# x of tile 1 loaded in halves on both queues, h_hi of tiles 0 and 1 straight from x, block 0 ahead of the packed rows

## The chip, the cores and the metric

One Trainium2 chip; the kernel runs on 8 cores at once, each with its own rows of the result. The time is device microseconds of the slowest core. Cores don't talk to each other.

## What is computed

Two graph layers over 3327 nodes with 512 features, `adj` (3327 x 3327, about 1% of it set, values 0.05 to 1, and its diagonal set):

```
h = relu(layernorm(x));   x = x + adj @ (h @ W) + bias
h = relu(layernorm(x));   x = x + A @ h
```

A is an attention factor, a softmax over those entries of a node's row where `adj` is exactly 1, and the node itself. If no off-diagonal entry of `adj` is 1, each row attends to itself alone and the second layer adds h. The kernel counts ones in `adj` while it works and keeps a general path for the case that it finds any; with these inputs it finds none, and that path isn't taken.

## The kernel before

**Work of a core.** A core owns R = 416 rows. It computes g = (adj rows) @ h, transposed: 512 features on four PSUM banks g_acc[c] of 128 features x 416 rows, summed over 26 node tiles of 128. Then g @ W, the residual and the second layer, for row blocks of 128, 128, 128 and 32; the last is packed as four parts of 128 columns over 128 partitions ("packed rows").

**Precision.** Each float32 operand is split into a high and a low float16 half. Per tile and bank there are three matmuls: h_hi by a_hi (L552), h_hi by a_lo (L553), h_lo by a_hi (L556); 12 of 416 columns a tile.

**Steps.** STEPS and LOADS group the tiles: eight steps of one tile (tile = step), then nine of two (step 8 is tiles 8 and 9, step 9 is 10 and 11, and so on to step 16). Nothing is scheduled at run time: each engine's instructions are written out in order, and semaphores connect them.

- SP issues the loads: half of x of tile 0 (L241), half of adjacency tile 0 (L245), x of tile 1 and 2 (L249), adjacency 1 (L253), then x and adjacency in turn. ScalarE's queue has the other halves of tile 0.
- VectorE, per step s: x_spread (bn_stats of x, L419) and x_variances (the aggregate, L425) for later steps, adj_low (a_lo, L432), h_low (h_lo, L452). LEAD = 3 says how far ahead the statistics run: in step s those of all steps that start within 3 tiles behind the last of s. So step 1 makes those of 3 and 4, step 5 those of 8, step 7 those of 9, step 8 those of 10. Order in a step: adj_low(s), first bn_stats, h_low(s), the other bn_stats, the aggregates.
- GpSimd, per step: `scales` from mean and variance: turn (L287), rstd (L289), line (L292). From step 11 on it also splits the weights.
- ScalarE, per step: adj_high (a_hi, L381), make_h per tile (h32 = relu(x * scale + bias) into one of four PSUM banks, L360), h_high (a copy of h32 to float16, L372); in steps 9, 10, 11, 13 and 14 a count of ones (L351). Tile 0 is different: h_hi comes straight from x (L390), and VectorE makes h32 itself (first_h, L438, and first_h_low, L444).
- TensorE: 16 warm-up matmuls (L561), then for each step all L552 and L553 of the step in pairs, then all L556.

Buffers: eight tile slots for h and a (RING), four banks for h32 (H_RING); make_h(t) waits for h_lo of tile t - 4.

**Rows.** After the last step: g_hi (ScalarE, L403), g_lo (VectorE, L520), and on TensorE: high products of block 0 (L587, L588), the 48 small matmuls of the packed rows (L604), low products of block 0 (L593), high of block 1, the spread matmul (L612, joins the packed rows' statistics; waits for spread_parts of VectorE, L529), low of block 1, block 2. VectorE handles the packed rows (L525 to L529), then block 0 (L503, L509, L510), and so on; SP stores all blocks (L277, L281).

Of the kernel before, what the change touches and what calls it, by code (L numbers as in the profile page):

```python
# [128 lines left out]
def own_rows(nc, dram, own, psum, stored, flag_made, ctx):  # L129

    with ExitStack() as buffers:
# [83 lines left out]
        first_h_made = sem("first_h_made")  # L215
# [139 lines left out]
        def act_tiles(act):  # L355
# [6 lines left out]

            def ring_free(t, n):
# [20 lines left out]
            load_first_x(act, 1)  # L384
# [21 lines left out]
        def act_rows(act):  # L406
            act.wait_ge(act_counted, len(CHUNKS) - 2)
            nc.scalar.activation(sign[:, 0, 0:1], ones[:], ACT.Copy).then_inc(act_warm, 1)
            act.wait_ge(act_warm, 1)
            for b in range(LAST):  # L410
                if b + 1 < LAST:
                    count_ones(act, LATE_COUNTS[b + 1])
                act.wait_ge(mean_turned, len(STEPS) + b + 1)
                nc.scalar.activation(h2_acc[b], x1[:, b, :], ACT.Relu, bias=minus_mean[:, b:b + 1]).then_inc(h2_made, 1)

        def dve_tiles(dve):
            def x_spread(t):
                dve.wait_ge(x_in[LOAD_OF[t]], 16 if t > 0 else 16 * len(HALF_COLS))
                nc.vector.bn_stats(bn6[:, t, 0, :], x[:, t, :]).then_inc(spread_done, 1)  # L419
# [16 lines left out]
            def first_h():  # L436
                dve.wait_ge(stat_done, 1)
                nc.vector.tensor_scalar(h32[0], x[:, 0, :], mv[:, 0, 0:1], line[:, 0, 0:1], ALU.subtract, ALU.mult  # L438
                                        ).then_inc(first_h_made, 1)

            def first_h_low():
                dve.wait_ge(h_hi_made, 1)
                dve.wait_ge(first_h_made, 1)
                nc.vector.scalar_tensor_tensor(out=h_lo[:, 0, :], in0=h32[0], scalar=0.0, in1=h_hi[:, 0, :],  # L444
                                               op0=ALU.max, op1=ALU.subtract).then_inc(h_lo_made, 1)

            def h_low(s):
# [3 lines left out]
                dve.wait_ge(h_made, t + n - 1)  # L451
# [23 lines left out]
            first_h()  # L475
            x_spread(2)
            first_h_low()
            x_variances(2)
            spread_steps = 3
            for s in range(1, len(STEPS)):  # L480
                last = sum(STEPS[s]) - 1
                ahead = [q for q in range(spread_steps, len(STEPS)) if STEPS[q][0] <= last + LEAD]
                spread_steps += len(ahead)
                tiles = [t for q in ahead for t in range(STEPS[q][0], sum(STEPS[q]))]
                adj_low(s)
                for t in tiles[:1]:
                    x_spread(t)
                h_low(s)
                for t in tiles[1:]:
                    x_spread(t)  # L490
                for q in ahead:
                    x_variances(q)

        def dve_rows(dve):
# [28 lines left out]
            dve.wait_ge(bias_added, len(BLOCKS))  # L523
            dve.wait_ge(last_done, 1)
# [7 lines left out]
            row_variances(0)  # L532
# [16 lines left out]
        def pe_products(pe):  # L549
            def times_high(t, c):  # L550
                hi = h_hi[:, t % RING, c * P:(c + 1) * P]
                nc.tensor.matmul(g_acc[c], hi, a_hi[:, t % RING, :], start=(t == 0), stop=False)  # L552
                nc.tensor.matmul(g_acc[c], hi, a_lo[:, t % RING, :], start=False, stop=False)  # L553
# [54 lines left out]
            low_times_weight(0)  # L608
# [531 lines left out]
```

## Time and profile before

| | |
|---|---|
| median of 3 runs | 83.07 us (82.84 to 83.56) |
| profiled execution | 82.85 us, its span 81.8 us |
| spans of the cores | 81.0 to 81.8 us |
| busy: TensorE, VectorE, ScalarE, GpSimd | 70.2, 60.7, 60.5, 42.6 us |
| loaded from HBM | 13.80 MB |

The profile is of core 3, the slowest. A span runs from the first to the last instruction of a core. In the timelines a row is: start, length, engine, line, operation, out<-in, form, count, and in brackets how long the engine was idle ahead of it and what ended that. Times are in us from the span's start. Names ending in q are an engine's queue of instructions and DMA issues.

### The profile page before, as it was taken

What the parts mean: (1) busy time and instruction counts of PE and PEld (TensorE: products, weight loads), DVE (VectorE), ACT (ScalarE), POOL (GpSimd) and SP (SyncE); (2) the same over time, 40 slices, a digit from 0 to 9 for tenths busy, and PEclk for the clock granted to TensorE, in tenths of its full rate; (3) what the DMA queues carried; (4) which work ended last, traced back from release to release, by engine and by line L of the source; (5) the groups of instructions that cost most, each with busy time, mean ns of one, the idle gap of its engine ahead of it and who ended that gap; (6) DMA issues with size and microseconds to landing.
All of it is one profiled execution on the core that took longest, in us unless ns stands there. A gap on an engine that the chain in (4) does not pass through costs nothing.

```text
span 81.8 us, 1637 instructions; the slowest of 8 cores (81.0 to 81.8 us)
## 1 busy us (share of the span) xinstructions
PE 70.2 (86%) x416; PEld 36.6 (45%) x416; DVE 60.7 (74%) x123; ACT 60.5 (74%) x86; POOL 42.6 (52%) x88
## 2 busy tenths in 40 slices
PE   0999449979999999999999999999999999994000
PEld 0334115545555555555555555555555545540000
DVE  3165969989999999889797998869920094886940
ACT  0723198499999999999999999999992345796300
POOL 3650443877252543676968787968996000143300
PEclk9999999999999999999999999999999999999955
DMA  0988999999999999999999950000000000000064
GB/s 0 242 159 224 289 298 306 343 335 292 346 348 334 315 337 343 343 318 279 290 326 296 297 115 9 4 0 0 8 8 4 0 4 12 0 4 5 27 254 146
DMA packets 6439, 14.85 MB, mean 182 GB/s; under 512 B 788, under 2 KB 2580, under 8 KB 6292
## 3 DMA queue, kind: packets, MB, share of 16 engines
q1 hardware_dynamic: 6132, 14.41, 56.9%
q10 hardware_dynamic: 288, 0.24, 0.9%
q14 instruction: 14, 0.11, 0.5%
q8 instruction: 5, 0.08, 0.4%
HBM read 13.80 MB, written 0.85 MB: 179 GB/s over the span
## 4 chain that ended last, share of the span: by engine, by line
PE 70%; DMA 9%; DVE 4%; issue 4%; ACT 3%; SPq 2%; POOL 2%; DVEq 0%; ACTq 0%; POOLq 0%
PE psum L552 20%; PE psum L556 20%; PE psum L553 20%; DMA adjT<-adjT_own 9%; PE psum L593 3%; PE psum L587 3%; PE psum L588 3%; ACT psum L360 2%; DVE rows_out L515 2%; ACT h_hi L372 1%; SPq L249 1%; PE psum L604 1%; DVE bn L509 1%; DVE x_own L503 1%; DVE bn L419 1%
## 5 line engine op out<-in xcount | busy, mean ns | idle before, releaser
L552 PE MATMUL psum<-a_hi,h_hi 128*128 128x416 f16 x104 | 35.2, 339 | 1.5 <-ACT h_hi L372 1.5
L553 PE MATMUL psum<-a_lo,h_hi 128*128 128x416 f16 x104 | 35.2, 339 | 0.0
L556 PE MATMUL psum<-a_hi,h_lo 128*128 128x416 f16 x104 | 21.1, 339 | 1.1 <-DVE h_lo L444 1.1
L360 ACT ACTIVATE psum<-x,line 128x512 f32<-128x512 f32 x25 | 18.7, 771 | 1.3 <-POOL line L292 1.1
L419 DVE BATCH_NORM_STATS2 bn<-x 128x6 f32<-128x512 f32 x26 | 17.8, 686 | 2.2 <-DMA x<-x_own 2.2
L452 DVE TENSOR_TENSOR h_lo<-psum,h_hi 128x1024 f16<-128x1024 f32 (+1 forms) x16 | 15.8, 987 | 3.7 <-ACT h_hi L372 3.7
L287 POOL TENSOR_SCALAR turn<-mv 128x2 f32<-128x2 f32 (+1 forms) x17 | 8.6, 509 | 16.0 <-DVE mv L425 15.7
L381 ACT ACTIVATE a_hi<-adjT 128x832 f16<-128x832 f32 (+1 forms) x17 | 12.3, 725 | 4.2 <-DMA adjT<-adjT_own 4.2
L432 DVE SCALAR_TENSOR_TENSOR a_lo<-adjT,a_hi 128x832 f16<-128x832 f32 (+1 forms) x17 | 14.3, 839 | 1.2 <-ACT a_hi L381 1.2
L552 PEld LDWEIGHTS psum<-a_hi,h_hi 128*128 128x128 f16 x104 | 10.2, 98 | 10.7 <-issue 2.9
L372 ACT ACTIVATE h_hi<-psum 128x1024 f16<-128x1024 f32 (+1 forms) x16 | 13.4, 838 | 1.5
L556 PEld LDWEIGHTS psum<-a_hi,h_lo 128*128 128x128 f16 x104 | 10.1, 98 | 9.4 <-issue 1.4
L553 PEld LDWEIGHTS psum<-a_lo,h_hi 128*128 128x128 f16 x104 | 10.2, 98 | 7.8
L289 POOL TENSOR_TENSOR rstd<-mv,minus_half 128x2 f32<-128x2 f32 (+1 forms) x17 | 11.0, 644 | 1.4
L351 ACT ACTIVATE sign<-adjT,minus_limit 128x832 bf16<-128x832 f32 (+2 forms) x8 | 11.3, 1413 | 0.1
L561 PE MATMUL psum<-zeros 128*128 128x512 f16 x16 | 5.8, 541 | 1.9 <-DVE zeros L455 1.9
L299 POOL TENSOR_SCALAR minus_mean<-mv 128x1 f32<-128x1 f32 x3 | 0.6, 192 | 12.0 <-DVE mv L510 12.0
L520 DVE SCALAR_TENSOR_TENSOR g_lo<-psum,g_hi 128x416 f16<-128x416 f32 x4 | 2.1, 584 | 5.4 <-ACT g_hi L403 5.4
L425 DVE BATCH_NORM_AGGREGATE mv<-bn 128x2 f32<-128x12 f32 x26 | 4.1, 188 | 1.1
L292 POOL TENSOR_TENSOR line<-turn,rstd 128x4 f32<-128x4 f32 (+1 forms) x17 | 3.7, 215 | 2.4
L316 POOL TENSOR_TENSOR w_lo<-w_raw,w_hi 128x512 f16<-128x512 f32 x4 | 4.6, 1158 | 0.3
L336 POOL TENSOR_TENSOR x_own<-x,bias 128x512 f32<-128x512 f32 x3 | 4.6, 1557 | 0.0
(60 smaller groups left out, 53.3 us busy)
## 6 DMA issues: line engine op xcount, KB each, us to landing
x<-x_own SPq DMA_DIRECT2D x9, 512.0 KB, 15.4
adjT<-adjT_own SPq DMA_DIRECT2D x9, 416.0 KB, 18.5
x<-x_own SPq DMA_DIRECT2D x7, 256.0 KB, 7.8
adjT<-adjT_own SPq DMA_DIRECT2D x7, 208.0 KB, 8.4
w_raw<-w SPq DMA_DIRECT2D x1, 1024.0 KB, 18.9
out<-rows_out SPq DMA_DIRECT2D x3, 256.0 KB, 3.2
bias<-b SPq DMA_DIRECT2D x1, 256.0 KB, 18.1
x<-x_own SPq DMA_DIRECT2D x1, 128.0 KB, 2.5
```

Of the source, the lines that this page charges most:

```text
L287: nc.gpsimd.tensor_scalar(turn[:, of, 1], mv[:, of, 0], -H_SCALE, 1.0, ALU.mult, ALU.mult).then_inc(mean_turned, 1)
L289: nc.gpsimd.tensor_tensor(rstd[:, of], mv[:, of, 1], minus_half[:, 0:n], ALU.pow).then_inc(rstd_done, 1)
L351: nc.scalar.activation(sign[:, 0:n, :], adjT[:, first:first + n, :], ACT.Sign, bias=minus_limit[:], accum_out=ones_seen[:, k:k + 1]).then_ ...
L360: nc.scalar.activation(h32[t % H_RING], x[:, t, :], ACT.Relu, bias=line[:, t, 1:2], scale=line[:, t, 0:1]).then_inc(h_made, 1)
L372: nc.scalar.activation(h_hi[:, slot:slot + n, :], psum[:, bank:bank + n, :], ACT.Copy).then_inc(h_hi_made, 1)
L381: nc.scalar.activation(a_hi[:, slot:slot + n, :], adjT[:, t:t + n, :], ACT.Copy, scale=ADJ_SCALE).then_inc(a_hi_made, 1)
L419: nc.vector.bn_stats(bn6[:, t, 0, :], x[:, t, :]).then_inc(spread_done, 1)
L432: nc.vector.scalar_tensor_tensor(out=a_lo[:, slot:slot + n, :], in0=adjT[:, t:t + n, :], scalar=ADJ_SCALE, in1=a_hi[:, slot:slot + n, :], ...
L452: nc.vector.tensor_tensor(h_lo[:, slot:slot + n, :], psum[:, bank:bank + n, :], h_hi[:, slot:slot + n, :], ALU.subtract).then_inc(h_lo_mad ...
L552: nc.tensor.matmul(g_acc[c], hi, a_hi[:, t % RING, :], start=(t == 0), stop=False)
L553: nc.tensor.matmul(g_acc[c], hi, a_lo[:, t % RING, :], start=False, stop=False)
L556: return nc.tensor.matmul(g_acc[c], h_lo[:, t % RING, c * P:(c + 1) * P], a_hi[:, t % RING, :], start=False, stop=(t == T - 1))
```

## The change

1. Loads: SP issues the first halves of x of tiles 0 and 1, then of adjacency tile 0; ScalarE's queue the second halves. Behind them SP goes on with x of tile 2 as before.
2. ScalarE: h_hi of tiles 0 and 1 straight from x; then make_h of these tiles, for h_lo. From step 2 on make_h comes ahead of adj_high. VectorE's first_h and first_h_low go; it uses h_low(0).
3. VectorE: the statistics' order is a list, AHEAD: step 1 makes those of step 3, ..., step 6 those of 8, step 7 none, step 8 those of 9, and each later step those of the next. They come ahead of adj_low(s), but in steps 1 and 8 behind it.
4. TensorE: all L552-like products of a step (a_hi), then all with a_lo, each behind its own wait.
5. Rows: block 0's low products ahead of the packed rows, on VectorE too; the two late counts in one of 7 tiles; block 2 stored from ScalarE's queue.

```diff
-LEAD = 3
 COUNTS = {9: (0, 2), 10: (2, 2), 11: (4, 2), 13: (6, 2), 14: (8, 2)}
-LATE_COUNTS = [(10, 9), (19, 2), (21, 5)]
+LATE_COUNTS = [(10, 9), (19, 7)]
+DIRECT = 2
+AHEAD = [[], [3], [4], [5], [6], [7], [8], []] + [[s] for s in range(9, len(STEPS))] + [[]]
+HALVED = 2
...
         def sync_loads(sp):
-            load_first_x(sp, 0)
+            for t in range(HALVED):
+                load_first_x(sp, t, 0)
             load_first_adj(sp, 0)
-            load_x(1)
...
             def h_high(s):
                 t, n = STEPS[s]
                 ring_free(t, n)
-                act.wait_ge(h_made, t + n - 1)
+                act.wait_ge(h_made, t + n)
...
-            load_first_x(act, 1)
+            for t in range(HALVED):
+                load_first_x(act, t, 1)
             load_first_adj(act, 1)
             act.wait_ge(constants, 1)
             nc.scalar.activation(sign[:, 0, 0:1], ones[:], ACT.Copy)
             adj_high(0)
-            act.wait_ge(stat_done, 1)
-            nc.scalar.activation(h_hi[:, 0, :], x[:, 0, :], ACT.Relu, bias=line[:, 0, 1:2],
-                                 scale=line[:, 0, 0:1]).then_inc(h_hi_made, 1)
+            for t in range(DIRECT):
+                direct_h_high(t)
+                if t > 0:
+                    adj_high(t)
+                make_h(t)
             for s, (t, n) in enumerate(STEPS):
-                if s > 0:
-                    adj_high(s)
+                if s >= DIRECT:
                     for k in range(t, t + n):
                         make_h(k)
+                    adj_high(s)
                     h_high(s)
                 if s in COUNTS:
                     count_ones(act, COUNTS[s])
...
         def act_rows(act):
...
             for b in range(LAST):
-                if b + 1 < LAST:
-                    count_ones(act, LATE_COUNTS[b + 1])
                 act.wait_ge(mean_turned, len(STEPS) + b + 1)
                 nc.scalar.activation(h2_acc[b], x1[:, b, :], ACT.Relu, bias=minus_mean[:, b:b + 1]).then_inc(h2_made, 1)
+                if b == 0:
+                    count_ones(act, LATE_COUNTS[1])
+            store_block(act, LAST - 1)
...
             x_spread(1)
             x_variances(1)
-            first_h()
+            h_low(0)
             x_spread(2)
-            first_h_low()
             x_variances(2)
-            spread_steps = 3
             for s in range(1, len(STEPS)):
-                last = sum(STEPS[s]) - 1
-                ahead = [q for q in range(spread_steps, len(STEPS)) if STEPS[q][0] <= last + LEAD]
-                spread_steps += len(ahead)
-                tiles = [t for q in ahead for t in range(STEPS[q][0], sum(STEPS[q]))]
-                adj_low(s)
-                for t in tiles[:1]:
-                    x_spread(t)
+                low_first = s == 1 or STEPS[s][1] > STEPS[s - 1][1]
+                if low_first:
+                    adj_low(s)
+                for q in AHEAD[s]:
+                    for t in range(STEPS[q][0], sum(STEPS[q])):
+                        x_spread(t)
+                    x_variances(q)
+                if not low_first:
+                    adj_low(s)
                 h_low(s)
-                for t in tiles[1:]:
-                    x_spread(t)
-                for q in ahead:
-                    x_variances(q)
...
             dve.wait_ge(bias_added, len(BLOCKS))
+            row_variances(0)
             dve.wait_ge(last_done, 1)
...
-            row_variances(0)
             dve.wait_ge(parts_joined, 1)
...
             for s, (t, n) in enumerate(STEPS):
+                pe.wait_ge(a_hi_made, s + 1)
                 pe.wait_ge(h_hi_made, s + 1)
+                for k in range(t, t + n):
+                    for c in range(C):
+                        times_high(k, c, a_hi)
                 pe.wait_ge(a_lo_made, s + 1)
                 for k in range(t, t + n):
                     for c in range(C):
-                        times_high(k, c)
+                        times_high(k, c, a_lo)
...
             high_times_weight(0)
+            low_times_weight(0)
             first, rows = BLOCKS[LAST]
...
             mm.then_inc(last_done, 1)
-            low_times_weight(0)
             high_times_weight(1)
```

## Rows read from the trace of the kernel before

**Rows 1.** The page, part 4: the chain that ended last, by engine.

```profile
PE 70%; DMA 9%; DVE 4%; issue 4%; ACT 3%; SPq 2%; POOL 2%; DVEq 0%; ACTq 0%; POOLq 0%
```

**Rows 2.** Timeline of TensorE, core 3: warm-up, tiles 0, 1, 3, step 9, products.

```profile
1.88 5.80 PE L561 MATMUL psum<-zeros 128*128 128x512 f16 x16 [1.88 <-DVE zeros L455]
...
10.17 0.86 PE L556 MATMUL psum<-a_hi,h_lo 128*128 128x416 f16 x4 [1.06 <-DVE h_lo L444]
12.16 0.34 PE L552 MATMUL psum<-a_hi,h_hi 128*128 128x416 f16 x1 [1.13 <-ACT h_hi L372]
...
16.97 0.34 PE L552 MATMUL psum<-a_hi,h_hi 128*128 128x416 f16 x1 [0.41 <-ACT h_hi L372]
...
31.73 0.34 PE L552 MATMUL psum<-a_hi,h_hi 128*128 128x416 f16 x1
...
65.50 0.38 PE L587 MATMUL psum<-w_hi,g_hi 128*128 128x512 f16 x1
```

**Rows 3.** Timeline of ScalarE, core 3: step 8, and a count in step 9.

```profile
23.81 0.89 ACT L381 ACTIVATE a_hi<-adjT 128x832 f16<-128x832 f32 x1
24.60 1.47 ACT L360 ACTIVATE psum<-x,line 128x512 f32<-128x512 f32 x2
26.16 1.02 ACT L372 ACTIVATE h_hi<-psum 128x1024 f16<-128x1024 f32 x1
...
30.61 0.98 ACT L351 ACTIVATE sign<-adjT,minus_limit 128x832 bf16<-128x832 f32 x1
```

**Rows 4.** Timeline of VectorE, core 3: parts of step 2, then of steps 7 and 8.

```profile
13.57 0.57 DVE L432 SCALAR_TENSOR_TENSOR a_lo<-adjT,a_hi 128x416 f16<-128x416 f32 x1
...
14.66 0.68 DVE L452 TENSOR_TENSOR h_lo<-psum,h_hi 128x512 f16<-128x512 f32 x1
15.25 0.20 DVE L425 BATCH_NORM_AGGREGATE mv<-bn 128x2 f32<-128x12 f32 x1
...
24.83 0.69 DVE L419 BATCH_NORM_STATS2 bn<-x 128x6 f32<-128x512 f32 x1
25.62 0.28 DVE L425 BATCH_NORM_AGGREGATE mv<-bn 128x2 f32<-128x12 f32 x2
25.82 0.97 DVE L432 SCALAR_TENSOR_TENSOR a_lo<-adjT,a_hi 128x832 f16<-128x832 f32 x1
...
27.36 1.23 DVE L452 TENSOR_TENSOR h_lo<-psum,h_hi 128x1024 f16<-128x1024 f32 x1
```

**Rows 5.** Timeline of GpSimd, core 3: scales of tile 1, and of step 9.

```profile
8.29 0.19 POOL L287 TENSOR_SCALAR turn<-mv 128x1 f32<-128x1 f32 x1 [1.92 <-DVE mv L425]
...
9.25 0.20 POOL L292 TENSOR_TENSOR line<-turn,rstd 128x2 f32<-128x2 f32 x1
...
26.06 0.78 POOL L287 TENSOR_SCALAR turn<-mv 128x2 f32<-128x2 f32 x1 [2.26 <-DVE mv L425]
...
27.77 0.20 POOL L292 TENSOR_TENSOR line<-turn,rstd 128x4 f32<-128x4 f32 x1
```

**Rows 6.** ScalarE's waits for adjacency tiles 0 and 1; then the engines' busy times from 4 to 6 us.

```profile
5.06 0.55 ACT L381 ACTIVATE a_hi<-adjT 128x416 f16<-128x416 f32 x1 [1.51 <-DMA adjT<-adjT_own]
...
9.97 0.55 ACT L381 ACTIVATE a_hi<-adjT 128x416 f16<-128x416 f32 x1 [2.69 <-DMA adjT<-adjT_own]
...
4.00:6.00 2.00, 2.00 (x6) 0.70 (x5) 1.19 (x3) 0.55 (x1) 1.28 (x5) 1.00 0.98 169
```

**Rows 7.** Timelines of VectorE and TensorE, core 3: packed rows, spread matmul.

```profile
68.29 0.29 DVE L525 SCALAR_TENSOR_TENSOR x_last<-psum,x_last 128x128 f32<-128x128 f32 x1 [0.89 <-PE psum L604]
...
69.15 0.18 DVE L529 TENSOR_TENSOR spread_parts<-spread_last,own_part 128x24 f32<-128x24 f32 x1 [0.17 <-DVE spread_last L527]
...
70.70 0.30 PE L612 MATMUL psum<-spread_parts,same_row 128*128 128x30 f32 x2
```

**Rows 8.** Stretches: length, busy PE PEld DVE ACT POOL, granted clock, DMA share, GB/s.

```profile
77.00:78.00 1.00, 0.00 (x0) 0.00 (x0) 1.00 (x3) 0.50 (x1) 0.23 (x1) 1.00 0.00 0
78.00:79.00 1.00, 0.00 (x0) 0.00 (x0) 0.56 (x2) 0.00 (x0) 0.00 (x0) 0.51 0.87 317
```

More of the change, by code:

```diff
@@ L214, in own_rows @@
         stat_done = sem("stat_done")
-        first_h_made = sem("first_h_made")
         h_made = sem("h_made")
@@ L237, in own_rows, with load_first_x @@
         ones_total = sem("ones_total")
-        def load_first_x(engine, half):
+        def load_first_x(engine, t, half):
             cols = HALF_COLS[half]
-            engine.dma_start(x[:, 0, cols], dram["x_own"][:, 0, cols]).then_inc(x_in[0], 16)
+            engine.dma_start(x[:, t, cols], dram["x_own"][:, t, cols]).then_inc(x_in[t], 16)
         def load_first_adj(engine, half):
@@ L272, in sync_loads, with store_block @@
                     [PART_ROWS, PART_COLS])).then_inc(last_in, 16)
+        def store_block(engine, b):
+            first, rows = BLOCKS[b]
+            engine.wait_ge(rows_made[b], 1)
+            engine.dma_start(dram["out"][first:first + rows, :], rows_out[0:rows, b, :]).then_inc(stored[b], 16)
         def sync_stores(sp):
@@ L278, in sync_stores @@
                          ).then_inc(stored[LAST], 16)
-            for b, (first, rows) in enumerate(BLOCKS[:-1]):
-                sp.wait_ge(rows_made[b], 1)
-                sp.dma_start(dram["out"][first:first + rows, :], rows_out[0:rows, b, :]).then_inc(stored[b], 16)
+            for b in range(LAST - 1):
+                store_block(sp, b)
         def scales(pool, s):
@@ L361, in make_h, with direct_h_high @@
                                      scale=line[:, t, 0:1]).then_inc(h_made, 1)
+            def direct_h_high(t):
+                act.wait_ge(stat_done, t + 1)
+                nc.scalar.activation(h_hi[:, t, :], x[:, t, :], ACT.Relu, bias=line[:, t, 1:2],
+                                     scale=line[:, t, 0:1]).then_inc(h_hi_made, 1)
             def ring_free(t, n):
@@ L406, in act_rows @@
         def act_rows(act):
-            act.wait_ge(act_counted, len(CHUNKS) - 2)
+            act.wait_ge(act_counted, len(CHUNKS) - 1)
             nc.scalar.activation(sign[:, 0, 0:1], ones[:], ACT.Copy).then_inc(act_warm, 1)
@@ L410, in act_rows @@
             for b in range(LAST):
-                if b + 1 < LAST:
-                    count_ones(act, LATE_COUNTS[b + 1])
                 act.wait_ge(mean_turned, len(STEPS) + b + 1)
                 nc.scalar.activation(h2_acc[b], x1[:, b, :], ACT.Relu, bias=minus_mean[:, b:b + 1]).then_inc(h2_made, 1)
+                if b == 0:
+                    count_ones(act, LATE_COUNTS[1])
+            store_block(act, LAST - 1)
         def dve_tiles(dve):
             def x_spread(t):
-                dve.wait_ge(x_in[LOAD_OF[t]], 16 if t > 0 else 16 * len(HALF_COLS))
+                dve.wait_ge(x_in[LOAD_OF[t]], 16 if t >= HALVED else 16 * len(HALF_COLS))
                 nc.vector.bn_stats(bn6[:, t, 0, :], x[:, t, :]).then_inc(spread_done, 1)
@@ L434, in adj_low @@
                                                op1=ALU.subtract).then_inc(a_lo_made, 1)
[L436 to L445, printed above, removed]
             def h_low(s):
@@ L450, in h_low @@
                 dve.wait_ge(h_hi_made, s + 1)
-                dve.wait_ge(h_made, t + n - 1)
+                dve.wait_ge(h_made, t + n)
                 nc.vector.tensor_tensor(h_lo[:, slot:slot + n, :], psum[:, bank:bank + n, :],
@@ L549, in pe_products, with times_high @@
         def pe_products(pe):
[L550 to L553, printed above, removed]
+            def times_high(t, c, a):
+                nc.tensor.matmul(g_acc[c], h_hi[:, t % RING, c * P:(c + 1) * P], a[:, t % RING, :],
+                                 start=(t == 0 and a is a_hi), stop=False)
             def times_low(t, c):
@@ L592, in low_times_weight @@
                 for k in range(C):
+                    if b == 0:
+                        pe.wait_ge(g_lo_made, k + 1)
                     mm = nc.tensor.matmul(product(b), g_lo[:, k, first:first + rows], w_hi[:, k, :], start=False,
@@ L597, in pe_products @@
             high_times_weight(0)
+            low_times_weight(0)
             first, rows = BLOCKS[LAST]
             for k in range(C):
-                pe.wait_ge(g_lo_made, k + 1)
                 for g, w in ((g_hi, w_hi), (g_hi, w_lo), (g_lo, w_hi)):
```

## The prediction

> **What bounds the kernel now.** I read the page's span and chain first, to see which engine carries the end. TensorE is 70% of the chain; loads are 9%, before the matmuls can run [rows 1]. Then TensorE's timeline, to see where it doesn't run. The reader is to see three short waits, all before tile 3: 1.06 us for h_lo of tile 0, 1.13 for h_hi of tile 1 (start 12.16) and 0.41 for tile 3 (start 16.97). From there it never waits until the weight products start at 65.50 [rows 2]. Step 9 starts at 31.73, so its eight steps of two tiles take 33.77, 4.22 us each, 2.11 a tile and 0.176 a matmul.
>
> So there are two questions: how much sooner can the head start, and do the feeders still keep up when the order of their work changes. For the second I read the timelines of ScalarE, VectorE and GpSimd [rows 3 to 5] and take what one instruction keeps its engine from the next: the busy time less the 0.08 to 0.1 by which neighbours overlap (a_hi at 23.81 is busy for 0.89, and the next one starts at 24.60). A two-tile step costs ScalarE 0.79 (a_hi) + 2 x 0.70 (make_h) + about 0.93 (h_high) + 0.98 in a step with a count. VectorE: bn_stats 0.61 (0.79 when the aggregate follows at once, 24.83 to 25.62), aggregate 0.12 for one tile and 0.20 for two, adj_low 0.48 or 0.89, h_low 0.60 or 1.14. GpSimd: scales are ready 1.2 us after turn starts for one tile (8.29 to 9.45) and 1.9 for two (26.06 to 27.97); turn starts 0.16 after the aggregate ends (25.90).
>
> In those rows turn takes 0.19 at 8.29 but 0.78 at 26.06, and it ends at 26.84, just behind adj_low (25.82 to 26.79), which held it up; with nothing in its way two tiles' scales take about 1.3. The Trainium skill, SBUF — State Buffer, "Who interferes with whom", says the same: VectorE and GpSimd share a port pair that one of them holds for a whole instruction. By that rule each early adj_low that now follows an aggregate directly delays its scales by up to 0.4 us, the trace agrees, and scales that nobody awaits at that moment lose nothing by it.
>
> **The head.** x of tile 1 and adjacency tile 0 swap places, in halves on two queues. SP issues as many DMAs ahead of adjacency tile 1 as before, so that lands near 9.9 again [rows 6]. ScalarE's third issue (about 0.45) and the table load behind it are over near 4.0, before any adjacency is in. Adjacency tile 0 was in at 5.0 on this core. It now has 256 KB more ahead of it, and from 4 to 6 us the loads moved only 169 GB/s [rows 6]: at that rate 1.5 us later, at the 240 or more of a good stretch 1.0. I take 6.3; ends 5.4 and 7.5.
>
> From there on this core: a_hi(0) 6.4 to 6.95; VectorE does adj_low(0), and bn_stats of tile 1 stands behind it, 7.5, so x of tile 1 being early is worth nothing in itself; aggregate 8.3, scales 9.8, h_hi(1) straight from x (0.72), then a_hi(1), ready at 11.15. Tile 0's h_lo no longer costs a wait: make_h(0) ends by 8.35 and h_low(0) at 9.1, when TensorE is still at tile 0. Tile 1 starts at 11.4 instead of 12.16. But adj_low(1), bn_stats(3) and the aggregate (1.39) run ahead of h_low(1): 11.25 + 1.39 + 0.69 = 13.35, against 11.4 + 1.41 wanted, a new wait of 0.6. Tile 2 starts at 14.15. The third wait of the kernel before goes, since h_hi(3) is ready at 15.9 and wanted at 16.25. With enough supply TensorE would run through from 14.15 and end 24 tiles later at 64.8, a gain of 0.7 (with adjacency tile 0 in at 5.4, up to 1.35).
>
> **The steps of two tiles, where I expect the loss.** Three edits meet here. ScalarE makes h32 ahead of a_hi. VectorE starts step 8 with adj_low(8). And the statistics of step 9 move from step 7 (LEAD gave them there; in the trace that aggregate runs at 25.62 [rows 4]) to step 8, behind adj_low(8). That closes a chain: a_hi(8) waits for both make_h of step 8, thus for scales(8); adj_low(8) waits for a_hi(8); bn_stats of tiles 10 and 11 queue behind it; scales(9) wait for these; h_hi(9) for scales(9). Worked out:
> VectorE from adj_low(1) at 11.25 has no wait: 0.48 + 0.91 + 0.60 in step 1, 4 x (0.79 + 0.12 + 0.48 + 0.60 = 1.99) in steps 2 to 5, 0.61 + 0.79 in step 6: aggregate(8) at 22.6.
> Scales(8): turn at 23.05, held until adj_low(6) ends (23.4), then 1.13, ready for ScalarE at 24.6.
> ScalarE: 2 x 0.70, a_hi(8) 26.0 to 26.9, h_hi(8) 26.8 to 27.8. TensorE starts step 8 at 28.05 (0.25 from ScalarE's end to the matmul). It was ready at 26.9: a wait of 1.1.
> VectorE, done with step 7 at 25.0, waits 2.0 for a_hi(8): adj_low(8) at 27.0, bn_stats 27.9 and 28.5, aggregate(9) 29.3, scales(9) 31.1.
> ScalarE idles until then: make_h 31.1 to 32.5, a_hi(9), h_hi(9) ready at 34.3. TensorE starts step 9 at 34.55; it was ready at 32.3: a wait of 2.3.
> Step 9 started at 31.73 before [rows 2]: 2.8 us later. If TensorE then runs through, the products start at 34.55 + 33.77 = 68.3 instead of 65.50.
> Does it? Later steps are at their edge: h_hi(s) to h_low(s), two bn_stats, aggregate, scales(s+2), 3.2 us on ScalarE comes to 8.2 for two steps, against 8.44; a step with a count takes ScalarE 4.1 to 4.25 against 4.22. I charge nothing, and 1.0 at the upper end. Nothing is won back, as TensorE is full.
>
> **Costed at nothing.** a_lo products after a_hi products: the same 12 matmuls a tile, each with its own weight load already. first_h and its h_lo leave VectorE, an h_low comes (about 0.7 less); ScalarE gets make_h(0) and h_hi(1) directly for a copy (0.9 more). Both lie ahead of the waits named. The last counts in one piece of seven tiles: about 2.8 us of ScalarE while TensorE does blocks 1 and 2; uncovered it would delay block 1's rows, whose mean comes 0.5 later.
>
> **The tail.** Block 0 whole first: its aggregate comes some 0.9 us earlier, but the packed rows' spread_parts comes later. It ended at 69.33 and the spread matmul ran at 70.70, 1.37 of slack [rows 7]. Now the low products of block 0 (four of 512 columns, 0.86) take the place of the 48 packed matmuls, so block 0's sum starts about where the packed one did, 68.4; its three steps are 0.80 + 0.80 + 0.12, and the packed steps, 1.04 from 68.29 to 69.33, follow: spread_parts near 71.15, and TensorE, free at 70.7, waits 0.5. Block 2's sum shifts by that. Its store moves to ScalarE's queue and so need not follow two others on SP, worth 0.0 to 0.4. Net +0.3 (0 to +0.6).
>
> **Sum.** 82.85 (profiled execution; span 81.8 and 1.05 around it) + 2.8 + 0.3 = 85.95. The median of the runs shown is 0.2 above that execution, so 86.1. Ends: adjacency tile 0 at 5.4 or earlier -0.65 (adjacency tile 1 then decides), latencies misread over this chain -0.7; adjacency at 7.5 +1.2, later steps up to +1.0, not all at once: 84.9 to 87.8.
>
> **Rivals.**
> *The feed holds, and the head's gain stays (faster, 81.9).* TensorE runs through from tile 2: 1.35 at an early adjacency tile 0, less 0.3 of the tail. It decides at scales(9): they must be there by 28.8, or h_hi(9) isn't ready at 32. For it: TensorE has no wait behind 16.97 in the trace, whatever order its feeders work in. Against it: scales(9) need a_hi(8), which needs scales(8). 8%.
> *Only half the loss (83.9).* VectorE is not waiting when a_hi(8) comes, or the aggregates come sooner, so that step 8 starts on time and step 9 is 1 us late. Against it: 2.0 us of idle VectorE would have to vanish. 9%.
> *TensorE's clock falls in the 2.3 us wait (88.4).* The granted clock is 1.00 from 77 to 78 and 0.51, the lower level of 1.2 GHz, from 78 to 79 [rows 8]; the last products end some 3.7 us behind 70.70, at 74.4, and only the two small matmuls of L619 come later. So it fell behind more idle time than I expect in one wait. If a wait does lower it, the 16 warm-up matmuls show a price: 5.8 us [rows 2], where 512 columns at 0.176 per 416 would take 3.5, thus 2.3 more. 8%. The Trainium skill, TensorE: Matmul & The Clock Gate, "HAM oscillation", tells of waits for data inside a loop behind which the next tile ran slow. By that rule the time would be the 88.4 of this rival; the trace has no wait inside the loop that long, so it neither agrees nor disagrees.
> *It doesn't do what it says:* x of tile 1 lands earlier but is read no earlier. That is within the forecast already.
>
> **How the numbers follow.** Forecast 75%, rivals 8, 9 and 8. A measurement of this kernel can tell about 1% (0.8 us) from no change. Faster by over 1%: the first rival, 0.08. Within: 0.04, the upper part of it and the lower edge of the second. Slower: 0.88. The range takes the forecast's own bounds and reaches down to half of the second rival and up near the third: 84.2 to 87.9.
>
> **What would show it.** VectorE idle some 2 us ahead of adj_low of step 8 (released by a_hi); ScalarE idle 1 us ahead of make_h of step 8 and 3 us ahead of that of step 9 (released by line); TensorE waiting about 1 and 2.3 us at two places between 26 and 35 us, released by h_hi; products near 68.3; the granted clock 1.00 throughout; no wait for h_lo of tile 0; a wait of 0.5 ahead of the spread matmul. I am wrong if VectorE has its bn_stats of tiles 10 and 11 done by 27, or if TensorE's start of step 9 is near 31.

## The result and the profile after

The changed kernel takes 90.11 us (median of 10 runs, 89.47 to 90.63), the kernel before, beside it on the same chip, 83.31 (82.66 to 84.15). The ratio is 1.084, 95% interval 1.079 to 1.089: **slower by 6.8 us**, where 2.8 and 0.3 had been forecast. The profiled execution took 90.56 us; its slowest core, core 6, has a span of 89.5, and core 3, on which the prediction is worked out, 87.0.

The page's chain by engine, which answers to [rows 1], then three groups of its fifth part (busy time and mean ns, then idle time ahead of them and what ended it):

```profile
PE 47%; DVE 17%; issue 12%; DMA 7%; ACT 5%; POOL 4%; ACTq 1%; DVEq 1%; POOLq 0%
...
L550 PE MATMUL psum<-a_hi,h_hi 128*128 128x416 f16 x104 | 22.6, 356 | 5.1 <-ACT h_hi L382 3.0
L365 ACT ACTIVATE psum<-x,line 128x512 f32<-128x512 f32 x26 | 19.5, 772 | 8.4 <-POOL line L297 8.3
L446 DVE SCALAR_TENSOR_TENSOR a_lo<-adjT,a_hi 128x832 f16<-128x832 f32 (+1 forms) x17 | 14.2, 837 | 13.3 <-ACT a_hi L391 13.3
```

TensorE's share of the chain fell from 70 to 47%. Two of the idle times form a ring: ScalarE waits for the scales (line), which GpSimd makes from VectorE's statistics, and VectorE waits for ScalarE's a_hi. TensorE's wait for h_hi is what comes out of it. Where they lie is in the timelines. TensorE on core 3, against [rows 2]: tile 0, tile 1, h_lo of tile 1, steps 8 and 9, and the first weight product:

```profile
9.05 0.86 PE L550 MATMUL psum<-a_hi,h_hi 128*128 128x416 f16 x4 [2.04 <-ACT h_hi L370]
...
12.74 0.86 PE L550 MATMUL psum<-a_hi,h_hi 128*128 128x416 f16 x4 [1.25 <-ACT a_hi L391]
...
14.90 0.86 PE L554 MATMUL psum<-a_hi,h_lo 128*128 128x416 f16 x4 [0.59 <-DVE h_lo L455]
...
29.47 1.57 PE L550 MATMUL psum<-a_hi,h_hi 128*128 128x416 f16 x8 [0.86 <-ACT h_hi L382]
...
36.11 1.57 PE L550 MATMUL psum<-a_hi,h_hi 128*128 128x416 f16 x8 [2.13 <-ACT h_hi L382]
...
70.22 0.38 PE L589 MATMUL psum<-w_hi,g_hi 128*128 128x512 f16 x1
```

VectorE on core 3, against [rows 4]; step 8 begins with adj_low(8):

```profile
25.80 0.69 DVE L455 TENSOR_TENSOR h_lo<-psum,h_hi 128x512 f16<-128x512 f32 x1
28.52 1.03 DVE L446 SCALAR_TENSOR_TENSOR a_lo<-adjT,a_hi 128x832 f16<-128x832 f32 x1 [2.04 <-ACT a_hi L391]
29.46 1.28 DVE L433 BATCH_NORM_STATS2 bn<-x 128x6 f32<-128x512 f32 x2
30.84 0.28 DVE L439 BATCH_NORM_AGGREGATE mv<-bn 128x2 f32<-128x12 f32 x2
```

ScalarE on core 3, against [rows 3, 6]: its wait for adjacency tile 0, then steps 8 and 9:

```profile
7.66 0.55 ACT L391 ACTIVATE a_hi<-adjT 128x416 f16<-128x416 f32 x1 [3.63 <-DMA adjT<-adjT_own]
...
26.11 1.48 ACT L365 ACTIVATE psum<-x,line 128x512 f32<-128x512 f32 x2 [0.75 <-POOL line L297]
27.54 0.88 ACT L391 ACTIVATE a_hi<-adjT 128x832 f16<-128x832 f32 x1
28.32 1.00 ACT L382 ACTIVATE h_hi<-psum 128x1024 f16<-128x1024 f32 x1
32.76 1.48 ACT L365 ACTIVATE psum<-x,line 128x512 f32<-128x512 f32 x2 [3.43 <-POOL line L297]
```

Read the last two fences together: adj_low(8) waits 2.04 us for a_hi(8) at 28.5; the two bn_stats behind it end at 30.7; the aggregate gives GpSimd its start, and ScalarE, idle for 3.43 us, gets line at 32.7. TensorE's 2.13 us ahead of step 9 is what is left of that.

Core 6, the slowest, does the same work at another pace. TensorE there in step 9, then its windows (length, busy PE, PEld, DVE, ACT, POOL, granted clock, DMA share, GB/s):

```profile
30.41 1.57 PE L550 MATMUL psum<-a_hi,h_hi 128*128 128x416 f16 x8 [0.87 <-ACT h_hi L382]
...
37.05 2.55 PE L550 MATMUL psum<-a_hi,h_hi 128*128 128x416 f16 x8 [2.14 <-ACT h_hi L382]
39.41 2.31 PE L550 MATMUL psum<-a_lo,h_hi 128*128 128x416 f16 x8
41.55 1.57 PE L554 MATMUL psum<-a_hi,h_lo 128*128 128x416 f16 x8
```

```profile
36.00:38.00 2.00, 0.94 (x4) 0.47 (x5) 1.89 (x2) 2.00 (x5) 0.20 (x1) 0.87 1.00 291
38.00:40.00 2.00, 2.00 (x7) 0.88 (x6) 1.78 (x5) 2.00 (x4) 0.00 (x0) 0.50 0.93 275
```

From 38 to 40 its granted clock is 0.50, the lower level of 1.2 GHz, and eight matmuls take 2.55 and 2.31 us instead of 1.57. The same fall stands behind step 9 on cores 0, 1 and 5, and not on 2, 3, 4 and 7, though all waited 2.1 us. It doesn't fall in the wait itself: on core 1 it is 1.00 up to 36.4 us, 0.8 behind the start of step 9 at 35.60, and 0.50 from there to 39.8.

On core 6 it fell in the head too, from 10.2 us on, behind the wait for tile 0:

```profile
9.98 1.39 PE L550 MATMUL psum<-a_hi,h_hi 128*128 128x416 f16 x4 [2.10 <-ACT h_hi L370]
...
13.77 0.87 PE L550 MATMUL psum<-a_hi,h_hi 128*128 128x416 f16 x4
...
10.00:12.00 2.00, 2.00 (x7) 0.94 (x8) 1.90 (x4) 0.51 (x1) 0.87 (x3) 0.54 1.04 303
```

That fall cost nothing: the slow matmuls fill the 1.25 us in which core 3 waits for a_hi(1), and tile 2 starts 6.55 us behind tile 0 on both (16.53 and 15.60).

The first weight products start at 71.93, 71.04, 70.41, 70.22, 71.08, 71.11, 72.49 and 69.78 us on cores 0 to 7; before they started at 64.93 to 65.50.

The tail, core 3, against [rows 7]: VectorE's spread_parts, and TensorE's wait for it.

```profile
75.64 0.18 DVE L529 TENSOR_TENSOR spread_parts<-spread_last,own_part 128x24 f32<-128x24 f32 x1 [0.17 <-DVE spread_last L527]
```

```profile
75.97 0.38 PE L615 MATMUL psum<-spread_parts,same_row 128*128 128x30 f32 x2 [0.38 <-DVE spread_parts L529]
```

The spread matmul comes 5.75 us behind the first product, where it came 5.20 behind it (65.50 to 70.70) [rows 2, 7], and the end of the span follows the first product by 16.8 us on this core, before by 16.3.

### The profile page after: what moved, and what is told of

Read it like the earlier page. It is cut to its first block, busy times and chain, and to the rows that moved or that the text cites. A ratio compares the mean times of both kernels' runs of the same rounds, so it can differ in the third digit from the quotient of the medians.

```text
span 89.5 us, 1652 instructions; the slowest of 8 cores (86.6 to 89.5 us)
## 1 busy us (share of the span) xinstructions
PE 74.4 (83%) x416; PEld 37.5 (42%) x416; DVE 60.6 (68%) x122; ACT 60.6 (68%) x85; POOL 40.9 (46%) x88
## 4 chain that ended last, share of the span: by engine, by line
PE 47%; DVE 17%; issue 12%; DMA 7%; ACT 5%; POOL 4%; ACTq 1%; DVEq 1%; POOLq 0%
PE psum L550 27%; PE psum L554 13%; DMA adjT<-adjT_own 7%; DVE bn L433 7%; DVE h_lo L455 3%; PE psum L597 3%; POOL rstd L294 2%; ACT a_hi L391 2%; PE psum L590 2%; PE psum L589 2%; ACT psum L365 2%; DVE bn L508 2%; DVE x_own L502 2%; DVE rows_out L514 1%; ACT h_hi L382 1%
## 5 line engine op out<-in xcount | busy, mean ns | idle before, releaser
L550 PE MATMUL psum<-a_hi,h_hi 128*128 128x416 f16 x104 | 22.6, 356 | 5.1 <-ACT h_hi L382 3.0
L365 ACT ACTIVATE psum<-x,line 128x512 f32<-128x512 f32 x26 | 19.5, 772 | 8.4 <-POOL line L297 8.3
L550 PE MATMUL psum<-a_lo,h_hi 128*128 128x416 f16 x104 | 22.5, 356 | 0.0
L554 PE MATMUL psum<-a_hi,h_lo 128*128 128x416 f16 x104 | 21.6, 345 | 0.5 <-DVE h_lo L455 0.5
L433 DVE BATCH_NORM_STATS2 bn<-x 128x6 f32<-128x512 f32 x26 | 17.0, 682 | 1.3 <-DMA x<-x_own 1.3
L455 DVE TENSOR_TENSOR h_lo<-psum,h_hi 128x1024 f16<-128x1024 f32 (+1 forms) x17 | 16.5, 970 | 0.0
L550 PEld LDWEIGHTS psum<-a_hi,h_hi 128*128 128x128 f16 x104 | 10.2, 100 | 14.7 <-issue 7.5
L292 POOL TENSOR_SCALAR turn<-mv 128x2 f32<-128x2 f32 (+1 forms) x17 | 4.1, 244 | 24.9 <-DVE mv L439 24.7
L554 PEld LDWEIGHTS psum<-a_hi,h_lo 128*128 128x128 f16 x104 | 10.2, 100 | 9.5 <-issue 2.0
L294 POOL TENSOR_TENSOR rstd<-mv,minus_half 128x2 f32<-128x2 f32 (+1 forms) x17 | 13.0, 764 | 1.4
L382 ACT ACTIVATE h_hi<-psum 128x1024 f16<-128x1024 f32 (+1 forms) x15 | 12.5, 832 | 0.0
L297 POOL TENSOR_TENSOR line<-turn,rstd 128x4 f32<-128x4 f32 (+1 forms) x17 | 4.3, 255 | 2.4
```

Source lines behind the costliest of these rows:

```text
L294: nc.gpsimd.tensor_tensor(rstd[:, of], mv[:, of, 1], minus_half[:, 0:n], ALU.pow).then_inc(rstd_done, 1)
L365: nc.scalar.activation(h32[t % H_RING], x[:, t, :], ACT.Relu, bias=line[:, t, 1:2], scale=line[:, t, 0:1]).then_inc(h_made, 1)
L455: nc.vector.tensor_tensor(h_lo[:, slot:slot + n, :], psum[:, bank:bank + n, :], h_hi[:, slot:slot + n, :], ALU.subtract).then_inc(h_lo_mad ...
L550: nc.tensor.matmul(g_acc[c], h_hi[:, t % RING, c * P:(c + 1) * P], a[:, t % RING, :], start=(t == 0 and a is a_hi), stop=False)
L554: return nc.tensor.matmul(g_acc[c], h_lo[:, t % RING, c * P:(c + 1) * P], a_hi[:, t % RING, :], start=False, stop=(t == T - 1))
```

## The experiments

Each edit is made to the changed kernel unless it says otherwise. A ratio is against the kernel before in the same series; changed runs are compared by it, since the kernel before took 82.9 to 84.1 us on the chips of the series.

**1. The scales of step 9 back in step 7.** Undoes one edit only: VectorE does the bn_stats of tiles 10 and 11 ahead of adj_low(7), not behind adj_low(8). Those of every later step move a step ahead as well.

```
-AHEAD = [[], [3], ..., [8], []] + [[s] for s in range(9, len(STEPS))] + [[]]
+AHEAD = [[], [3], ..., [8]] + [[s] for s in range(9, len(STEPS))] + [[], []]
```

> Only the statistics of step 9 move, from step 8 back to step 7, and those of every later step one step ahead as well. Theory A (scales of step 9 wait behind adj_low of step 8): TensorE's wait of 2.1 us ahead of step 9 goes and the one ahead of step 8 is 0.3 to 0.6; with it go the stretches at the lower clock behind step 9, so about 86.4 us against 90.1. Theory B (the feed of the two-tile steps is too slow as a whole, the wait only moves): TensorE waits at several later steps, 88.5 or more. Theory C (most of the loss is in the head, from the late adjacency tile 0): 89 or more.

Measured: 86.8 us against 84.06, ratio 1.033 (1.025 to 1.041). VectorE, core 0: the two bn_stats run at 25.09, ahead of adj_low(7), and adj_low(8) waits 0.50 us only. TensorE there:

```profile
27.35 0.86 PE L550 MATMUL psum<-a_lo,h_hi 128*128 128x416 f16 x4 [0.36 <-DVE a_lo L446]
...
29.26 1.57 PE L550 MATMUL psum<-a_hi,h_hi 128*128 128x416 f16 x8 [0.34 <-ACT h_hi L382]
```

Waits of 0.86 and 2.13 us became 0.36 and 0.34, and step 9 has none; the clock is 1.00 behind it. By the ratios 5.1% (4.2 us) are gone with one list.

**2. a_hi ahead of make_h on ScalarE.** Cuts the same ring at another link: a_hi(8) needs no scales.

```
     for k in range(t, t + n):
-        make_h(k)
-    adj_high(s)
+    adj_high(s)
+    for k in range(t, t + n):
+        make_h(k)
     h_high(s)
```

> Only ScalarE's order from step 2 on is that of the kernel before: a_hi ahead of make_h. Theory A (the chain scales 8, make_h 8, a_hi 8, adj_low 8, statistics 9 is what costs): a_hi of step 8 no longer waits for scales, adj_low of step 8 starts at once, and the wait ahead of step 9 falls from 2.1 us to 0.3 or less, with no fall of the clock behind it: about 86.2 us. Theory B (VectorE is late by its own work): the wait stays near 2 us, 89.5 or more.

Measured: 86.3 us, ratio 1.027 (1.017 to 1.038). TensorE ahead of step 8, core 0:

```profile
28.94 1.57 PE L550 MATMUL psum<-a_hi,h_hi 128*128 128x416 f16 x8 [0.25 <-ACT h_hi L382]
```

A wait of 0.25 us is left there, and at most 0.14 ahead of step 9. Either link cut alone takes away nearly all of it, so neither the list nor ScalarE's order is the cause by itself: the ring of both is.

**3. The loads as before.** Adjacency tile 0 ahead of x of tile 1, that one whole on SyncE's queue; all else as changed.

```
-    for t in range(HALVED):
-        load_first_x(sp, t, 0)
+    load_first_x(sp, 0, 0)
     load_first_adj(sp, 0)
+    load_x(1)
```

> Only the first loads are those of the kernel before: adjacency tile 0 ahead of x of tile 1, which is whole. Theory A: adjacency tile 0 is there at 5.0 to 5.5 us instead of 7.1 to 8.5, x of tile 1 at 7.0 to 7.7; tile 0 starts some 1.5 us sooner, the waits ahead of steps 8 and 9 stay (0.9 and 2.1): about 88.2 us. Theory C (the head is most of the loss): 86 or less. Rival (x of tile 1 first is worth what it costs): 90 or more.

Measured: 88.77 us, ratio 1.056 (1.044 to 1.068). Adjacency tile 0 lands at 4.7 to 6.6 us again; the waits ahead of steps 8 and 9 stay. This run also prices the clock, since core 1 kept it and core 3 lost it. TensorE's step 9 and two windows, core 1 and then core 3:

```profile
34.72 1.57 PE L549 MATMUL psum<-a_hi,h_hi 128*128 128x416 f16 x8 [2.13 <-ACT h_hi L382]
36.12 1.57 PE L549 MATMUL psum<-a_lo,h_hi 128*128 128x416 f16 x8
...
36.00:38.00 2.00, 2.00 (x13) 1.12 (x12) 1.60 (x5) 2.00 (x4) 0.21 (x2) 1.00 1.07 304
```

```profile
34.91 2.15 PE L549 MATMUL psum<-a_hi,h_hi 128*128 128x416 f16 x8 [2.13 <-ACT h_hi L382]
36.85 2.72 PE L549 MATMUL psum<-a_lo,h_hi 128*128 128x416 f16 x8
...
36.00:38.00 2.00, 2.00 (x8) 0.87 (x6) 1.64 (x5) 2.00 (x4) 0.10 (x1) 0.50 0.95 294
```

The same wait, 2.13 us, and two clocks. Products start at 68.83 to 69.52 on the four cores that kept it, at 70.35 to 70.54 on the four that lost it: 1.3 us between their means.

**4 and 5. Matmuls of zeros into the wait.** Ten of 416 columns ahead of step 9, which add zeros to g_acc[0]; in (4) also 24 instead of 16 warm-up matmuls.

```
+    if s == 9:
+        for _ in range(10):
+            nc.tensor.matmul(g_acc[0], zeros[:, 0:P], zeros[:, 0:R], start=False, stop=False)
     pe.wait_ge(a_hi_made, s + 1)
```

> TensorE gets work where it waits: 24 warm-up matmuls instead of 16, and 10 matmuls of zeros, added to the sums, ahead of step 9; they end before the inputs they stand ahead of are there. No wait of another engine changes. Theory A with the clock as a cause of its own: all cores show a granted clock of 1.00 up to the products, step 9 takes 4.2 us on each, and the slowest cores lose 1.5 to 2 us: about 88.3. Rival (the clock's fall costs nothing, as later steps wait for their inputs anyway): 90.0 or more.

> The changed kernel with 10 matmuls of zeros ahead of step 9, added to the sums, and the 16 warm-up matmuls as they are. The run with both additions showed full clock, but its stores landed over 1 us later; here that should not be. Theory A (the clock's fall behind the wait is a cost of its own, 1.3 to 1.7 us on the cores that have it): the clock is 1.00 from 34 to 42 us on every core, products between 69.5 and 71.3, about 88.7 us against 90.1 to 91. Rival (it costs nothing): equal to the changed kernel, 1.084 times the kernel before.

Measured: (4) 90.82 us, ratio 1.079 (1.068 to 1.090); (5) 88.84 us, ratio 1.066 (1.055 to 1.076). In (5) the clock is 1.00 on all eight cores from 26 to 42 us (on core 5 it had fallen in the head, to 0.50 from 9.7 to 13.1, as on core 6 above), TensorE is done with the zeros in time (core 3: 10 matmuls at 34.41, then still 0.38 of wait ahead of step 9 at 36.71), and products start at 69.80 to 71.02: from 1.084 to 1.066, 1.5 us. (4) has the same clock and products at 70.0 to 71.5, but not the time: behind the first product its span lasts 18.0 to 18.4 us, in (5) 16.5 to 16.8. The part that is longer is the stores, which land up to 5.2 us after their issue instead of up to 3.6 in (5); two transfers of instructions of 16 KB start there 12.6 to 13.2 us behind the first product, where (5) has one. What eight more matmuls in the program have to do with it I only guess (they move the place at which instructions are fetched); (4) is inconclusive for the clock.

**6. Three edits undone.** Experiments 1, 2 and 3 together.

> The changed kernel with three edits undone: statistics of step 9 in step 7, a_hi ahead of make_h from step 2 on, first loads as before. The direct h_hi, the order of TensorE and the changed rows stay. Theory A (these three hold the loss of the head and of the middle): products within 0.5 us of the kernel before (65.0 to 66.0), and what is left is the rows' 0.5 to 0.8: 83.3 to 84.3, ratio 1.00 to 1.01. Theory B (direct h_hi or the order on TensorE costs too): products at 67 or later, ratio 1.02 or more.

Measured: 84.05 us against 82.87, ratio 1.012 (1.006 to 1.017). Products start at 64.75 to 66.27.

**7. The rows as before too.** The packed rows ahead of block 0's low products, its variances behind them, all stores on SyncE's queue, the last counts in two pieces.

```
-LATE_COUNTS = [(10, 9), (19, 7)]
+LATE_COUNTS = [(10, 9), (19, 2), (21, 5)]
...
     mm.then_inc(last_done, 1)
+    low_times_weight(0)
     high_times_weight(1)
```

> As the run with three edits undone, and the rows as in the kernel before (packed rows ahead of block 0's low products, late counts in two, block 2 stored by SP). Theory A: the spread matmul no longer waits (0.4 to 0.5) and the span behind the first product is 16.0 to 16.5 instead of 16.4 to 17.1: 0.5 us less than that run, ratio 0.995 to 1.003. Rival (the rows' edits are neutral): equal to it.

Measured: 83.4 us, ratio 1.007 (1.004 to 1.011), 0.65 us below experiment 6 beside it by the medians (0.35 by the two ratios). The spread matmul is at +5.21 and the last product ends at +8.96 us behind the first, as before; in experiment 6 and the changed kernel at +5.75 and +9.58. What is left of the change here (h_hi of tiles 0 and 1 from x, a_lo products behind a_hi products, VectorE's order) costs the last 0.7%; no run takes these three apart.

**8. The kernel before, with the new loads.** The opposite cut: nothing of the change but x of tile 1 in halves ahead of adjacency tile 0, on both queues. To the kernel before:

```
-    load_first_x(sp, 0)
+    load_first_x(sp, 0, 0)
+    load_first_x(sp, 1, 0)
     load_first_adj(sp, 0)
-    load_x(1)
```

> The kernel before with the first loads alone changed. Theory A (the late adjacency tile 0 delays a_hi of tile 0 and all behind it, and TensorE is full afterwards): adjacency tile 0 at 7 to 8.8 instead of 4.6 to 5.5, tile 0 starts 1 to 2 us later, but tile 1 waits less, so products 0.8 to 2 us later: 84.3 to 85.5, ratio 1.01 to 1.025. Rival (the kernel before has slack in its head for it): ratio 1.00.

Measured: 84.92 us, ratio 1.018 (1.004 to 1.033). Adjacency tile 0 lands at 7.1 to 8.6, tile 0 starts on TensorE at 8.7 to 10.2, products at 65.88 to 67.39.

**9. Later loads held back.** SyncE waits for both halves of adjacency tile 0 before it issues x of tile 2.

```
+    sp.wait_ge(adj_in[0], 16 * len(HALF_ROWS))
     for g in range(1, len(LOADS)):
```

> The changed kernel, with SyncE holding x of tile 2 and all loads behind it until both halves of adjacency tile 0 have landed. Asks why that tile's ScalarE half lands at 7.1 to 8.5 us in the changed kernel. Theory A (the 2 KB packets of the later loads, issued by SyncE at 2.0 us and after, take turns with it on the same DMA engines): now the half lands at 5.8 to 6.6, tile 0 starts on TensorE at 7.9 to 8.7, and later tiles may come up to 2 us later, so that tile 1 waits longer. Theory B (the stretch from 4 to 6.5 us is slow for all packets, whoever sends them): the half still lands at 7.0 or later. Theory C (the issues on ScalarE's own queue are late): its issue time does not move, and neither does the landing.

Measured: one run, 90.56 us. The ScalarE half lands at 6.92, 6.68, 6.61, 7.15, 6.55, 7.10, 6.89 and 7.03 us on cores 0 to 7, mean 6.87; in the changed kernel at 7.95, 7.05, 7.75, 7.57, 8.43, 7.13, 8.50 and 7.13, mean 7.69; before, the whole tile was in at 4.62 to 5.54, mean 5.16. So Theory A has a part of 0.8 us, and the landing lies between what it (5.8 to 6.6) and Theory B (7.0 or later) had. The time is no shorter, as x of tile 2 and what follows it now come later, and TensorE waits 0.66 to 2.18 us for h_lo(1). The Trainium skill, DMA: Bandwidth & Descriptors, "Queues, rings and completion order", says that each DMA engine goes round the queues that have work for it, a packet from one and then from the next; the trace agrees, with these 0.8 us.

What remains, 1.7 by the landings and 1.9 by the start of the half's last packet (6.40 instead of 4.50), has two parts, seen in the trace's DMA packets (means of the eight cores). The half's first packet starts at 4.15 us instead of 3.36, as x of tile 1 now goes ahead of it: 0.8 us for its 256 KB. Its 128 packets then start over 2.25 us instead of 1.14, although the other sender is silent. That second part isn't bytes. Windows of core 0, with only that tile in flight from about 5 us:

```profile
4.00:5.00 1.00, 1.00 (x4) 0.40 (x3) 0.90 (x2) 0.02 (x1) 0.56 (x3) 1.00 0.97 161
5.00:6.00 1.00, 1.00 (x4) 0.29 (x2) 0.01 (x1) 0.00 (x0) 0.73 (x2) 1.00 0.26 47
6.00:7.00 1.00, 1.00 (x5) 0.39 (x4) 0.00 (x0) 0.00 (x0) 0.21 (x2) 1.00 0.09 27
```

The DMA engines are busy for 0.26 and 0.09 of the time and move 47 and 27 GB/s: they stand still while the tile is awaited. The last 33 packets of the tile, 28 of them of ScalarE's half, take 39 ns each and start only between 6.0 and 6.5 us, four microseconds after the issue at 1.98. They are late because they start late. What holds them back isn't seen in the trace and stays open.

**10. x of tile 1 in halves behind adjacency tile 0.** With the edits of 1, 2 and 7. On both queues:

```
-    for t in range(HALVED):
-        load_first_x(sp, t, 0)
+    load_first_x(sp, 0, 0)
     load_first_adj(sp, 0)
+    load_first_x(sp, 1, 0)
```

> The changed kernel with scales(9) back in step 7, a_hi ahead of make_h, the rows as before, and x of tile 1 still in halves on both queues, but behind adjacency tile 0. Keeps of the change only the direct h_hi of tiles 0 and 1, TensorE's order and VectorE's order. If the order of issue decides, adjacency tile 0 lands as before (4.5 to 5.5 us) and x of tile 1 at 5.5 to 6.5, about 1 us sooner than whole on SyncE's queue; tile 1 then starts up to 0.7 sooner than with the loads as before: time 82.4 to 83.3, ratio 0.990 to 1.002. Rival: start-up packets are slow whatever the order and the halves trickle to 7.5: ratio 1.005 to 1.01, as with whole loads.

Measured: 83.95 us against 83.52, ratio 1.008 (1.004 to 1.012): the rival. Adjacency tile 0 is in at 4.7 to 6.0, but now the ScalarE half of x of tile 1 lands at 6.6 to 8.2. Whatever is issued third on that queue comes late. Left are waits of 1.0 to 1.3 (a_hi(1)), 0.59 (h_lo(1)) and 0.36 us (a_lo(7)).

**11 and 12. adj_low between bn_stats and the aggregate.** (11) has ScalarE's order as changed, (12) a_hi first; both else as 10.

```
     for s in range(1, len(STEPS)):
+        if s + 2 < len(STEPS):
+            for t in range(STEPS[s + 2][0], sum(STEPS[s + 2])):
+                x_spread(t)
         adj_low(s)
+        if s + 2 < len(STEPS):
+            x_variances(s + 2)
         h_low(s)
```

> As the run before, but ScalarE's order as in the changed kernel (make_h, a_hi, h_hi), and VectorE in each step s: spreads of step s + 2, adj_low(s), aggregates of s + 2, h_low(s). So the scales of a step are always two steps ahead and adj_low fills the time in which bn_stats is read out. Expected if the waits ahead of steps 7 to 9 come from how late the aggregates stand: none above 0.3 us remains there, products at 64.4 to 65.0, ratio 0.985 to 0.997. Rival: spreads ahead of adj_low push a_lo back at the start, where x of tiles 3 and 4 has only just landed: waits on a_lo of 0.3 to 0.8 in steps 1 to 3, ratio 1.00 to 1.01.

> As the run before, with a_hi ahead of make_h on ScalarE. Expected within 0.3% of it; if GpSimd's line is still late behind step 7, it is 0.3 to 1% faster, since a_hi no longer waits behind make_h.

Measured: (11) 83.92 us, ratio 1.008 (1.003 to 1.014); (12) 82.85, ratio **0.994 (0.989 to 0.999)**. VectorE of (12), core 0, then GpSimd:

```profile
22.86 1.28 DVE L432 BATCH_NORM_STATS2 bn<-x 128x6 f32<-128x512 f32 x2
24.06 0.57 DVE L445 SCALAR_TENSOR_TENSOR a_lo<-adjT,a_hi 128x416 f16<-128x416 f32 x1
24.55 0.27 DVE L438 BATCH_NORM_AGGREGATE mv<-bn 128x2 f32<-128x12 f32 x2
24.74 0.64 DVE L454 TENSOR_TENSOR h_lo<-psum,h_hi 128x512 f16<-128x512 f32 x1
25.29 1.27 DVE L432 BATCH_NORM_STATS2 bn<-x 128x6 f32<-128x512 f32 x2
```

```profile
24.98 0.19 POOL L292 TENSOR_SCALAR turn<-mv 128x2 f32<-128x2 f32 x1 [1.10 <-DVE mv L438]
```

A step is 2.43 us (22.86 to 25.29) where experiment 10 took 2.63 (21.61 to 24.24): the aggregate no longer waits out the bn_stats. And turn takes 0.19, not the 0.34 to 0.37 it takes with an adj_low behind the aggregate. The Trainium skill, SBUF — State Buffer, "Who interferes with whom", says that a VectorE instruction with two inputs in SBUF contends with a GpSimd one that reads there, and one with a single SBUF input, outside the modes that take both ports, doesn't; adj_low has two, h_low one, and by that rule the new order frees GpSimd at the right moment; the trace agrees. The waits for h_lo(1) and a_lo(7) are gone, and products start at 64.39 to 65.01 us against 64.93 to 65.50. ScalarE's order is worth 1.4% here (1.008 to 0.994), more than the 0.3 to 1% expected. In (11) a_hi(8) again stands behind make_h, and step 8 waits 0.46 to 0.49 on five of the eight cores and 0.82 on a sixth, where I had expected none above 0.3: that expectation missed. Cores 4 and 7 of its profile had a clock of 0.79 and 0.82 from 8 to 16 us, so its profile isn't compared beyond that.

## Why the prediction was right in kind and wrong in size

Forecast 86.1, measured 90.1, beyond the range's 87.9. **The mechanism of the two-tile steps was right:** the wait for a_hi(8) on VectorE (2.04 us, forecast 2.0), ScalarE's two idles (0.75 and 3.43, forecast 1 and 3), TensorE's waits (0.86 and 2.13, forecast 1.1 and 2.3), a wait of 0.6 for h_lo(1) (0.59), none for that of tile 0. Experiments 1 and 2 show it from two sides. Three steps failed or were sized wrong, one after another on the slowest core:

*Adjacency tile 0 at 6.3 (ends 5.4 and 7.5).* It landed at 7.57 on core 3 and at 8.50 on core 6. I divided 256 KB by a rate of 169 to 240 GB/s. That treats the start-up as a pipe, where doubling what is ahead delays by the bytes. By experiment 9 the bytes ahead hold the half's first packet back by 0.8 us, less than I took; 0.8 is the sharing with later loads, and the rest of the 2.5 (mean) is packets that start late with the DMA engines at 0.26 and 0.09. A rate of that stretch says how little was moved, and nothing about how soon the next issue would be served. Also, I worked on core 3 alone and counted one core's landing, where the time is that of the slowest of eight. Experiment (8) prices the whole move of the loads at 1.8% (1.5 us) and (3) at 2.8% (2.3 us).

*Clock 1.00 throughout.* It fell behind the start of step 9 on four cores. I had it as a rival at 8%, and priced it at 2.3 us by the warm-up. It cost 1.3 us within (3), 1.5 in (5). The argument had been that the fall at 78 us stood behind more idle time than one wait [rows 8]; but the waits of 0.86 and 2.13 us stand 4.5 us apart, and no row of before showed what two such waits do. The fall in the head of core 6, behind a single wait of 2.10 us, shows that one is enough, though core 4 waited 2.63 there and kept its clock. The Trainium skill, TensorE: Matmul & The Clock Gate, "HAM oscillation", tells of tiles that start cold behind waits for data, longer ones than these; carried over to 2.1 us, step 9 would run slow, and here the trace agrees on four cores of eight only.

*Later steps at nothing, tail at 0.3.* On core 3 the products follow step 9 by 34.11 us instead of 33.77: three pauses of 0.1. The tail's order came out as worked out (wait for spread_parts 0.38, forecast 0.5), but the last product is 0.62 later and the store on ScalarE's queue gave nothing back: it is issued at +13.70 us and lands 2.3 to 3.0 later, while the one on SyncE ahead of it lands 2.7 to 4.0 after its issue at +13.04. Experiments 6 and 7 put the rows at 0.35 to 0.65.

The sum again, with what was measured on core 6: 85.95 + 2.2 (tile 0 at 8.50, not 6.3) + 0.3 (step 9 at 37.05, not 34.55, less those 2.2) + 1.7 (products 35.44 behind step 9, not 33.77: the clock and the pauses) + 0.4 (17.0 behind the products, not 16.3 + 0.3) = 90.55, against 90.56. Over the edits, by ratios: the ring 2.8 to 3.2 (experiments 1 and 2, less the clock), the loads 1.5 to 2.3, the clock 1.5, the rows 0.35 to 0.65, the rest 0.6. That is 6.8 to 8.3 for 6.8; each of the first three has an interval of some 0.8 either way. Undone together in experiment 6, ring, loads and clock give 7.2%, 6.0 us, where one by one they add up to 5.8 to 7.0.

*The rivals.* That the feed holds is refuted by 2.04 us of idle VectorE. "Half the loss" would have needed the scales two steps ahead, as in experiment 1. That the early x of tile 1 is worth nothing in itself held: it is in by 6.1 us, and its bn_stats runs at 8.8, behind adj_low(0).

## What to carry to other kernels

When two engines feed a third in fixed orders, write down the ring of who waits for whom over one step, and look for an instruction that stands behind one it doesn't need: here bn_stats behind adj_low(8), a_hi(8) behind make_h. With either one alone the waits behind it were 0.7 us and less; the two together close a ring worth 3 us, and then the clock can fall behind its wait. A load put ahead of the first needed one cost more here than its bytes by the bandwidth of that stretch, so price it by a landing of the same place in the queue, and take the worst core.

## What the runs showed of the hardware

- The third transfer on ScalarE's queue lands at 7.7 us (mean of the cores), the second at 5.5, in the changed kernel, where the third is adjacency tile 0, and at 7.7 and 5.2 in experiment 10, where it is x of tile 1. With SyncE's later loads held back it lands at 6.9, the DMA engines of core 0 0.26 and then 0.09 busy (experiment 9).
- Equal waits of 2.13 us, a wait of 0.86 some 4.5 us ahead of them, on eight cores of one program: the granted clock fell to 0.50 on four, 0.4 to 0.8 us after TensorE had started again, and stayed at 1.00 on the others. Ten matmuls of zeros in the wait kept it on all (experiment 5). On core 6 one wait of 2.10 us ahead of tile 0 was enough.
- An aggregate directly behind its bn_stats starts 0.18 us later than the next bn_stats would (0.79 instead of 0.61); with adj_low between the two this is gone, and a step takes 2.43 us instead of 2.63 (experiments 10 and 12).
- Stores landed up to 5.2 us after their issue in experiment 4, where two 16 KB instruction transfers ran at their issue instead of one, in every other run within 4.1. That the one causes the other isn't shown.
